# Twelve buffers for the expert weights of the sorted tiles in place of six, over the memory of the arrays read back at the end

**Trace summary.** The page is one execution under the profiler, slowest core; times in us unless marked ns, Lnnn a source line. Parts: engine busy times, 40 slices in busy tenths (PEclk is TensorE's granted clock), DMA queues, the critical chain, the costliest instruction groups (busy, mean ns, idle before and its releaser), DMA issues.

```text
span 1226.2 us, 25773 instructions
## 1 busy us (share of the span) xinstructions
PE 1010.8 (82%) x9414; PEld 790.9 (64%) x9430; DVE 727.2 (59%) x2248; ACT 493.4 (40%) x1225; POOL 321.2 (26%) x516
## 2 busy tenths in 40 slices
PE   4899999999998799878687888778886578888891
PEld 3577777777776455567475667566664458878891
DVE  6586586686674244265777676767686665222334
ACT  1462552553552222035555555555556353212120
POOL 0000000000000651454436454454111113232231
PEclk8999999999998899899999989999998899999996
DMA  9052251351451999200000000000000046788875
GB/s 352 15 147 66 81 145 51 94 145 36 109 145 57 284 404 420 88 1 2 1 2 1 19 1 19 2 18 2 19 8 12 18 172 234 275 277 272 285 259 170
DMA packets 69045, 144.28 MB, mean 118 GB/s; under 512 B 4896, under 2 KB 55360, under 8 KB 66784
## 3 DMA queue, kind: packets, MB, share of 16 engines
q1 hardware_dynamic: 64352, 132.36, 32.8%
q0 software_dynamic: 4608, 10.79, 2.7%
HBM read 96.83 MB, written 46.30 MB: 117 GB/s over the span
## 4 chain that ended last, share of the span: by engine, by line
PE 42%; DVE 22%; issue 18%; DMA 6%; ACT 6%; POOL 5%; POOLq 0%; DVEq 0%; ACTq 0%; SPq 0%
PE bank L1876 8%; DVE neg_max L731 5%; PE bank L631 4%; DMA R<-in_ffn_gu 4%; PE bank L582 3%; PE bank L653 3%; PE bank L2013 3%; PE bank L695 2%; PE bank L1904 2%; PE bank L828 2%; DVE R L704 2%; PE bank L835 2%; POOL sorted_x L1089 2%; PE bank L661 2%; ACT R L760 2%
## 5 line engine op out<-in xcount | busy, mean ns | idle before, releaser
L760 ACT ACTIVATE R<-bank,neg_max 128x128 f32<-128x128 f32 (+2 forms) x576 | 189.0, 403 | 135.2 <-DVE neg_max L731 135.1
L1077 POOL TENSOR_SCALAR R<-cf,ids_rel 128x128 bf16<-128x128 f32 x256 | 168.6, 678 | 39.2 <-PE bank L1993 38.8
L631 PE MATMUL bank<-cf,R 128*128 128x128 f32 x864 | 140.4, 288 | 34.3 <-ACT R L769 20.3
L731 DVE TENSOR_REDUCE neg_max<-bank 128x2 f32<-128x352 f32 (+2 forms) x216 | 129.8, 608 | 29.2 <-PE bank L614 23.8
L631 PEld LDWEIGHTS bank<-cf,R 128*128 128x128 f32 x864 | 99.8, 147 | 55.8 <-ACT R L760 42.5
L1029 POOL TENSOR_TENSOR rstd<-mean_var,cf 128x2 f32<-128x2 f32 x24 | 4.7, 196 | 456.2 <-DVE mean_var L891 456.2
L783 ACT ACTIVATE R<-bank 128x1024 bf16<-128x1024 bf16 x72 | 70.4, 1020 | 71.2 <-PE bank L582 70.9
L1876 PE MATMUL bank<-R 64*116 64x256 f32 (+1 forms) x512 | 97.7, 399 | 0.0
L2165 PE MATMUL bank<-xsT,R 128*128 128x128 f32 x576 | 75.4, 285 | 20.5 <-DMA R<-in_ffn_w 19.8
L2165 PEld LDWEIGHTS bank<-xsT,R 128*128 128x128 f32 x576 | 70.7, 198 | 24.9 <-DMA R<-in_ffn_w 18.2
L582 PE MATMUL bank<-cb,R 128*128 128x128 bf16 x1008 | 68.9, 230 | 21.5 <-DVE R L559 21.5
(11 more groups left out here) (258 smaller groups left out, 1901.6 us busy)
## 6 DMA issues: line engine op xcount, KB each, us to landing
R<-in_ffn_w SPq DMA_DIRECT2D x48, 864.0 KB, 7.2
sorted_x<-cmp SPq DMA_DIRECT2D x8, 4128.0 KB, 16.9
R<-in_ffn_gu SPq DMA_DIRECT2D x16, 1392.0 KB, 21.4
R<-in_ffn_dn SPq DMA_DIRECT2D x16, 768.0 KB, 18.6
xs_words<-sorted_x SPq DMA_DIRECT2D x48, 129.0 KB, 3.7
R<-token_y SPq DMA_DIRECT2D x8, 384.0 KB, 6.2
rows<-R SPq DMA_DIRECT2D x8, 224.0 KB, 2.3
out_x<-x_all SPq DMA_DIRECT2D x16, 96.0 KB, 2.5
```

What stands on the lines that cost most here:

```text
L631: ins = nc.tensor.transpose(PT[u % 2][:, at + g * P:at + (g + 1) * P], probs[:, u % 3, g * kw + c0:g * kw + c0 + P], ident)
L731: nc.vector.tensor_reduce(neg_max[:, u % 4, 0:g], score_bank(a, u)[:, 0:g * kw].rearrange("p (g k) -> p g k", g=g), AX, ALU.max, negate=Tr ...
L760: ins = nc.scalar.activation(probs[:, u % 3, g * kw:(g + 1) * kw], score_bank(a, u)[:, g * kw:(g + 1) * kw], ACT.Exp, bias=neg_max[:, u % ...
L1077: ins = nc.gpsimd.tensor_scalar(comb_s[i % 2][:, t, j, :], cst("iota_tok"), ids_rel[:, j:j + 1], None, ALU.is_equal)
```

**Starting point.**

- time, median of 3: 1225.4 us (1220.67 to 1228.06)
- the profiled execution: 1228.47 us, span 1226.2 us
- PE busy: 1010.8 us (82%)
- PEld busy: 790.9 us (64%)
- DVE busy: 727.2 us (59%)
- ACT busy: 493.4 us (40%)
- POOL busy: 321.2 us (26%)
- mean granted TensorE clock: 0.951
- first and last gate-and-up matmul of the sorted tiles (line 2165): 1007.1 and 1194.0 us
- weights of one tile, issue to landing (min/median/max): 4.4 / 7.2 / 11.2 us
- store of one tile's result, issue to landing (min/median/max, 1040 to 1190 us): 3.7 / 5.9 / 7.4 us

**Task.**

```python
E, TOPK, FF, HID = 16, 2, 384, 192
def moe_ffn(x2d, w_router, w_gate_up, w_down):
    probs = jax.nn.softmax(x2d @ w_router, axis=-1)
    vals, idx = jax.lax.top_k(probs, TOPK)
    vals = vals / jnp.sum(vals, axis=-1, keepdims=True)
    combine = jnp.sum(jax.nn.one_hot(idx, E, dtype=x2d.dtype) * vals[..., None], axis=1)
    out = jnp.zeros_like(x2d)
    for e in range(E):
        gate, up = jnp.split(x2d @ w_gate_up[e], 2, axis=-1)
        h = jax.nn.silu(gate) * up
        out = out + combine[:, e:e + 1] * (h @ w_down[e])
    return out
```

**Patch.** The ring of weights gets twelve slots (`WSLOTS`, equal to `TURN`) in place of `WRING`, six, which reach over the memory of `y_back`; `y_back` now begins where the ring begins. Tile t+12 is loaded once the down of tile t is done. The loads of tiles 6 to 11 no longer wait for the down of tiles 0 to 5: they are issued between the loads of rows, after one wait for VectorE's last use of that memory by the attention (`c_u`). The semaphores of the first layer's rings are used again for the new slots, so the counts waited for begin at what those left (`w1_loaded`).

```diff
+WSLOTS = TURN
-        w1_ring = [R[:, at + j * W1:at + (j + 1) * W1] for j in range(WRING)]
-        at += WRING * W1
+        w1_ring = [R[:, at + j * W1:at + (j + 1) * W1] for j in range(WSLOTS)]
         y_back = R[:, at:at + 2 * NT * C].rearrange("p (k n c) -> p k n c", k=2, n=NT)
-        assert at + 2 * NT * C <= RALL - 4 * FF
+        at += WSLOTS * W1
+        assert at <= RALL - 4 * FF
...
+        def w1_loaded(j):
+            return 16 * len([k for k in range(NPAIR) if k % RING == j % RING]) if j < 2 * RING else 0
...
             def rows_ahead(t, j):
                 load_rows(t + WRING, j, lambda: (sp.wait_ge(s("f_xT"), t + 1), sp.wait_ge(s("f_place"), t + 1)))
+            sp.wait_ge(s("c_u"), nth_square("h", B - 1))
             for t in range(WRING):
+                load_weights(t + WRING, t + WRING)
                 rows_ahead(t, t)
-            for t in range(WRING):
-                load_weights(t + WRING, t, lambda: sp.wait_ge(s("f_y"), t + 1))
 
             sp.wait_ge(s("e_tiles"), 2)
             sp.wait_ge(s("scattered"), 64 * B)
-            for t in range(EARLY - WRING, WRING + 4):
-                rows_ahead(t, t % WRING)
-
-            def f_body(n, more, j0=0):
-                for j in range(j0, TURN, 2):
+
+            def f_body(n, more, first=False):
+                for j in range(0, TURN, 2):
                     for r in range(2):
-                        if more or j + r + 4 + WRING < TURN:
+                        if (more or j + r + 4 + WRING < TURN) and (j or not first):
                             rows_ahead(n * TURN + j + r + 4, (j + r + 4) % WRING)
                     for r in range(2):
                         t = n * TURN + j + r
-                        if more or j + r + WRING < TURN:
-                            load_weights(t + WRING, (j + r) % WRING, lambda: sp.wait_ge(s("f_y"), t + 1))
-            f_body(0, True, WRING)
+                        if more:
+                            load_weights(t + WSLOTS, j + r, lambda: sp.wait_ge(s("f_y"), t + 1))
+            f_body(0, True, True)
             turns(sp, NSORT // TURN, f_body, first=1)
...
             def f_gate_up(t, j, n):
                 for r in range(2):
-                    pe.wait_ge(s(f"w1_loaded{(j + r) % WRING}"), 16 * (n * (TURN // WRING) + (j + r) // WRING) + 16)
-                    w = w1_ring[(j + r) % WRING]
+                    slot = (j + r) % WSLOTS
+                    pe.wait_ge(s(f"weights{slot}"), 16 * (n + (j + r) // WSLOTS) + w1_loaded(slot) + 16)
+                    w = w1_ring[slot]
...
```

More of the change, by code:

```diff
@@ L446, in build @@
             s(f"b_rows{j}")
-        for j in range(RING):
-            s(f"ring_gu{j}")
-            s(f"ring_dn{j}")
+        for j in range(WSLOTS):
+            s(f"weights{j}")
         for r in range(2):
@@ L452, in build @@
                 s(f"{n}{r}")
-        for j in range(WRING):
-            s(f"w1_loaded{j}")
         for j in range(WRING):
@@ L927, in load_gate_up @@
             def load_gate_up(j):
-                sp.dma_start(ring_gu[j % RING], d["ffn0_gu"][j]).then_inc(s(f"ring_gu{j % RING}"), 16)
+                sp.dma_start(ring_gu[j % RING], d["ffn0_gu"][j]).then_inc(s(f"weights{j % RING}"), 16)
             def load_down(j):
-                sp.dma_start(ring_dn[j % RING], d["ffn0_dn"][j]).then_inc(s(f"ring_dn{j % RING}"), 16)
+                sp.dma_start(ring_dn[j % RING], d["ffn0_dn"][j]).then_inc(s(f"weights{RING + j % RING}"), 16)
             for j in range(2):
@@ L967, in load_weights @@
                 sp.dma_start(w1_ring[j], d["ffn1_w"][bass.ds(expert, 1)].rearrange("a p w -> (a p) w"))\
-                    .then_inc(s(f"w1_loaded{j}"), 16)
+                    .then_inc(s(f"weights{j}"), 16)
             def load_rows(t, j, ready=lambda: None):
@@ L1956, in b_gate_up @@
                     w = ring_gu[j % RING]
-                    pe.wait_ge(s(f"ring_gu{j % RING}"), 16 * (j // RING) + 16)
+                    pe.wait_ge(s(f"weights{j % RING}"), 16 * (j // RING) + 16)
                     if r == 0:
@@ L1989, in b_body @@
                     w = ring_dn[j % RING]
-                    pe.wait_ge(s(f"ring_dn{j % RING}"), 16 * (j // RING) + 16)
+                    pe.wait_ge(s(f"weights{RING + j % RING}"), 16 * (j // RING) + 16)
                     for c in range(DC0):
@@ L2168, in f_gate_up @@
                 for r in range(2):
-                    w = w1_ring[(j + r) % WRING]
+                    w = w1_ring[(j + r) % WSLOTS]
                     for c in range(DC1):
```

**Outcome.** Run time went down by 1.5%.

The changed kernel takes 1208.12 us (1204.04 to 1212.53) against 1226.09 us of the kernel before in the same comparison: ratio 0.9849, 95% interval 0.9822 to 0.9876. Two further comparisons gave 0.9844 (0.9812 to 0.9875) and 0.9872 (0.9842 to 0.9901). So it is faster: by the medians 18.0, 17.0 and 14.4 us.

What follows compares the result with a forecast made beforehand. Two loops at nearly one pace, TensorE's and that of copies and stores, were taken to bound the stage. From 1225.4 us, 19.8 of weight waits go and 8.4 come back at the result bank: 1214.0 us, range 1204.0 to 1223.5.

Steps and rivals of the forecast that it cites:

- The waits for weights, 19.8 us, go: Stage from 1007 to 1194 us: issuing weights three pairs further ahead removes up to all 19.8 us of TensorE's 16 waits.
- TensorE needs 7.02 us of its own for a pair: TensorE's loop: 7.59 us between the same matmuls of two pairs, less a 0.57 us wait for weights.
- The stores land no sooner and give back 0.6 us in each of 14 pairs, 8.4 us: Steady pairs: TensorE finds the one result bank not yet copied, costing about 0.6 us in some 14 pairs, 8.4 us.
- The DMA engines would be near full, at 0.97: Same stage: no transfer removed, so DMA share rises from 0.84 at 8.13 us a pair to about 0.97 at 7.02.
- The store loop may already set the pace, then only 3 us are left: Strongest way to no gain: all 19.8 us become result-bank waits; earlier end of loads leaves about 3 us, 1222.5 us.
- at nearly one pace: From 1007 to 1194 us, TensorE's loop and the loop of copy, two stores, their landing, next copy run nearly equally fast.

**Why the forecast was right in its way and too small in its size.**

The forecast was 1214.0 us (range 1204.0 to 1223.5, with a chance of 0.72 for faster), a gain of 11.4 us; measured was a gain of 18.0 us (1226.09 to 1208.12 us, ratio 0.9849, interval 0.9822 to 0.9876). The direction and the two causes named were right; two sizes were off, and both made the gain too small.

**The main cause.** A pair of tiles needs its weights for gate and up, and its down frees their slots. With six slots, tile t+6 could be loaded only once the down of tile t was done, and 864 KB that land in 7.2 us (up to 11.2) came too late in 16 cases: TensorE waited 19.8 us for weights in the 187 us of the stage. One such case in the kernel before:

```profile
1111.57 2.12 PE L2181 MATMUL bank<-R 128*128 128x192 f32 x12
...
1115.14 1.49 SPq L967 DMA_DIRECT2D R<-in_ffn_w  x2
...
1121.39 1.58 PE L2165 MATMUL bank<-xsT,R 128*128 128x128 f32 x12
...
1124.04 1.60 PE L2165 MATMUL bank<-xsT,R 128*128 128x128 f32 x12 [1.08 <-DMA R<-in_ffn_w]
```

The down at 1111.57 freed two slots, the loads into them were issued from 1115.14 to 1116.63, and their tiles were wanted at 1121.39 and 1122.97, 6 to 7 us later; the second had not landed. Two tiles of lead more add a pair, 6.75 us, which makes some 13 us (an estimate from these rows), longer than the longest landing of 11.2 us. With twelve slots TensorE waits 0 us for weights. That the slots as such do nothing was shown by twelve slots with the old times of issue: 1.0007 of the kernel before, with 18.0 us of waits. That it is the lead was shown by eight tiles of lead in place of six, which gave 0.9884 and 0.9899 with 3.7 us of waits.

**"The waits for weights, 19.8 us, go": right.** All of them went. Most of them lie in the steady stretch, not at the start (16.4 of the 19.8 us after 1040 us): with only the loads of tiles 6 to 11 issued early and all later ones at the old times, 15.0 us of the waits stayed and the gain was 4.5 us.

**"TensorE needs 7.02 us of its own for a pair": too large, and with it the sum left a term out.** It was read from a pair in which the wait for weights cut the 24 gate-and-up matmuls in two, and only the wait was taken off: 7.59 - 0.57. The trace of the kernel before also holds a pair without a cut, of 6.75 us:

```profile
1043.04 1.61 PE L2172 MATMUL bank<-xsT,R 64*128 64x128 f32 x24
...
1049.79 1.61 PE L2172 MATMUL bank<-xsT,R 64*128 64x128 f32 x24
```

The changed kernel's pair from 1127.50 to 1134.25 us takes the same 6.75 us. So such a wait cost about 0.27 us beyond its own length. A wait for the result bank does too: the changed kernel's pair from 1134.25 to 1141.60 us is 7.35 us long with a wait of 0.33, which leaves 0.27. With that the stage adds up. Between the first and the last gate and up, the waits for weights went (-19.8) and waits came for the result bank (6.2 - 0.8 = 5.4), for rows (0.8) and for VectorE's product (0.3): -13.3 us, where -17.2 us were measured. Sixteen waits became eight, which gives 8 x 0.27 = 2.2 us, and one stretch at the lower clock less gives some 1.7 us (last section). Together these are the missing 3.9 us, but both are estimates from single pairs and stretches.

**"The stores land no sooner and give back 0.6 us in each of 14 pairs, 8.4 us": right in kind, too large.** The give-back is there: waits of TensorE for the result bank, which VectorE copies out only when earlier stores have landed, went from 0.8 to 6.2 us, 5.4 us in six pairs. It comes of the stores, as said: with two result buffers in the changed kernel the bank waits went to 0.8 us and the time by another 8.3 us. What did not hold is the step from a DMA share near 1 to late stores. Of the stores issued from 1040 to 1145 us the median landed in 6.1 us in the kernel before, at a share of 0.82, and in 5.3 us in the changed one, at 0.95 (5.7 and 5.5 us in its other two profiles). In the changed kernel with two result buffers, again at 0.95, it was 6.5 us. So the landing doesn't follow from the share alone. Loads do delay stores: without any weights after tile 11 the median of the same window was 2.4 us. The Trainium skill, page "DMA: Bandwidth & Descriptors", section "Queues, rings and completion order", says that each engine takes turns among its queues packet by packet, and that a completion count lands only after every earlier write of that engine, across its queues; the 2.4 against 5.3 us agree with both, and no run here tells which of the two it is.

**"The DMA engines would be near full, at 0.97": right, and harmless to TensorE.** The share was 0.95 from 1040 to 1145 us. The changed kernel with two result buffers moved 408 GB/s at a share of 1.03 from 1070 to 1100 us while TensorE was busy in 30.00 of 30.00 us. The lead lets it do so: with two result buffers the waits for weights were 15.1 us at a lead of six tiles, 2.2 at eight and 0 at twelve.

**"The store loop may already set the pace, then only 3 us are left": a small part was true.** With two result buffers and nothing else changed, the kernel before took 1223.69 us in place of 1228.07 us, 4.4 us less (ratio 0.9956, interval 0.9933 to 0.9980), while 15.1 us of waits for weights stayed. So both loops cost something, weights first; 1.9 us of it is the lag of the last store behind the last down, and how the rest splits stays open. The forecast had put both loops "at nearly one pace", and neither alone was the limit: more weight buffers gave 14 to 18 us, more result buffers 4.4, both 25 us (1228.07 to 1202.77 us).

**What to carry to other kernels.**

Count the lead of a prefetch in time, from the event that frees the buffer to the use, and hold it against the longest landing in the trace, not the median; here two tiles more gave what six tiles more gave, as far as it can be measured. When a wait splits a stream of matmuls, the pair without the wait is shorter by more than the wait (0.27 us here), so take the engine's own pace from an unbroken pair. Where two loops run at one pace, expect the second to take back part of the gain, and look whether its buffer can be doubled in the same change: here that was 1.5 KB per partition and 8.3 us (15.9 us with the lead of eight).

**What the runs showed that had not been expected.**

Indirect stores of 128 rows of 768 bytes land in a median of 2.4 us when no loads of weights run beside them (from 1040 to 1145 us, no weights after tile 11). With loads of 864 KB under way in the same window the medians are 5.1 to 6.5 us, 5.1 with a lead of eight and 6.5 with twelve slots and two result buffers.

A short idle stretch of TensorE in this stage was followed by a stretch at the lower clock, at times. In the kernel before, TensorE was busy for 0.60 of the 4 us before 1058 us, and the granted clock of the next 4 us was 0.65, a mean of both levels (1.0 is 2.4 GHz, 0.5 is 1.2 GHz):

```profile
1054.00:1058.00 4.00, 0.60 (x3) 0.93 0.92 322
1058.00:1062.00 4.00, 4.00 (x25) 0.65 1.02 415
```

The columns are PE busy, PEclk, DMA share, GB/s. There were two such stretches between 1007 and 1194 us in the kernel before and one in the changed kernel, where TensorE had waited 2.4 us for the result bank before 1064.4 us (granted 0.81 from 1062 to 1066 us, 0.76 in the next 4 us). In the changed kernel with two result buffers there was none from 1014 us to the end of the stage. A removed wait is worth a little more than its length for this reason too; by these rows the stretch cost (1 - 0.65) x 4 + (1 - 0.93) x 4 = 1.7 us at most. The 24 gate-and-up matmuls that ran in it took 4.55 us in place of 2.84, which is 1.7 us too.
